# Half-precision rotated biases, a block-diagonal state tile and a new order at the chunk border of a state-space mixer

**Trace summary.** One profiled execution on the slowest core, in us unless ns is written; L12 is line 12 of the kernel. 1 busy time (PEld: TensorE's weight loads), 2 busy tenths in 40 slices (PEclk: granted clock), 3 DMA queues, 4 the chain that ended last, 5 costly groups with the idle time before them and its releaser, 6 DMA issues.

```text
span 5075.3 us, 124318 instructions
## 1 busy us (share of the span) xinstructions
PE 4842.7 (95%) x44960; PEld 3098.9 (61%) x44960; DVE 3812.8 (75%) x6810; ACT 3199.5 (63%) x7688; POOL 1431.7 (28%) x1163
## 2 busy tenths in 40 slices
PE   1999999999999999999999999999999999999999
PEld 0566666666666666666666666666666666666665
DVE  6777777777777777777777777777777777777775
ACT  2666666666666666666666666666666666656664
POOL 2222233222233222233222332222332222322223
PEclk9999999999999999999999999999999999999999
DMA  3000000000000000000000000000000000000000
GB/s 91 14 26 26 26 11 16 26 26 26 26 10 18 26 26 26 22 7 24 26 26 26 9 18 26 26 26 26 10 18 26 26 26 14 14 26 26 26 18 14
DMA packets 56821, 117.51 MB, mean 23 GB/s; under 512 B 5027, under 2 KB 5283, under 8 KB 55715
## 3 DMA queue, kind: packets, MB, share of 16 engines
q1 hardware_dynamic: 56422, 111.10, 6.6%
HBM read 77.52 MB, written 33.55 MB: 22 GB/s over the span
## 4 chain that ended last, share of the span: by engine, by line
PE 69%; DVE 16%; issue 7%; ACT 6%; DMA 1%; SPq 0%; DVEq 0%; ACTq 0%
PE bank L1002 23%; PE bank L1045 10%; PE bank L1125 6%; PE bank L1065 5%; PE bank L1073 5%; PE bank L1028 4%; PE bank L1176 4%; PE bank L1080 3%; PE bank L1189 2%; PE bank L1190 2%; PE bank L1094 2%; DVE bshare L976 2%; DVE arena L766 2%; DVE arena L750 1%; ACT arena_r L490 1%
## 5 line engine op out<-in xcount | busy, mean ns | idle before, releaser
L451 ACT ACTIVATE arena<-bank,gw 128x128 f32<-128x128 f32 x4096 | 1114.2, 383 | 660.1 <-PE bank L1028 659.3
L400 POOL TENSOR_TENSOR state<-state,dec 128x256 f32<-128x256 f32 x256 | 166.8, 652 | 2734.5 <-PE bank L1073 2734.5
L1002 PE MATMUL bank<-x_hi,w_hi 128*128 128x512 f16 x2304 | 882.6, 383 | 13.1 <-issue 8.6
L1002 PE MATMUL bank<-x_hi,w_lo 128*128 128x512 f16 x2304 | 875.6, 380 | 1.3 <-issue 1.3
L1002 PE MATMUL bank<-x_lo,w_hi 128*128 128x512 f16 x2304 | 875.8, 380 | 0.0
L766 DVE TENSOR_TENSOR arena<-bank,arena 128x512 f32<-128x512 f32 x1024 | 657.0, 683 | 108.8 <-PE bank L1045 108.8
L740 DVE TENSOR_TENSOR arena<-bank,cshare 128x512 f32<-128x512 f32 x512 | 353.9, 691 | 429.4 <-PE bank L1125 429.4
L1045 PE MATMUL bank<-arena 64*128 64x128 f32 x8192 | 594.9, 285 | 0.0
L1125 PE MATMUL bank<-trig_r,rot_r 98*128 98x512 f32 x1024 | 540.5, 533 | 32.5 <-ACT feat_t L637 23.6
L1045 PEld LDWEIGHTS bank<-arena 64*128 64x128 f32 x8192 | 496.9, 187 | 96.6 <-issue 64.2
L740 DVE TENSOR_TENSOR arena<-bank,bshare 128x512 f32<-128x512 f32 x512 | 353.6, 691 | 227.5 <-PE bank L1125 159.7
(11 more groups left out here) (165 smaller groups left out, 8704.4 us busy)
## 6 DMA issues: line engine op xcount, KB each, us to landing
xn<-in_u_dram SPq DMA_DIRECT2D x32, 1024.0 KB, 5.6
res<-in_u_dram SPq DMA_DIRECT2D x128, 256.0 KB, 3.0
out_dram<-res SPq DMA_DIRECT2D x128, 256.0 KB, 2.0
arena<-in_w_in_dram SPq DMA_DIRECT2D x4, 1216.0 KB, 9.1
wo<-in_w_out_dram SPq DMA_DIRECT2D x1, 2048.0 KB
rot<-in_mh_bias_dram SPq DMA_DIRECT2D x6, 256.0 KB
mh<-in_mh_bias_dram SPq DMA_DIRECT2D x1, 512.0 KB
bout_bc<-in_bout_dram SPq DMA_DIRECT2D x1, 256.0 KB
```

Of the source, the lines that this page charges most:

```text
L451: e = nc.scalar.activation(decay[:, i, j, b, q, :], dbank[j][:, (2 * q + b) * T:(2 * q + b + 1) * T], ACT.Exp, bias=gw[:, 2 * i + b, h:h + 1])
L1002: m = mm(bank[:, :], w[:, k, c0:c0 + P], x[:, k, :], start=(k == 0 and i == 0), stop=(k == KD - 1 and i == 2))
```

**Starting point.**

| what | value |
|---|---|
| time, median of 3 runs | 5072.57 us (5072.39 to 5073.87) |
| the profiled execution: its own time, its span | 5077.08 us, 5075.3 us |
| PE (TensorE) busy, granted clock | 95%, 0.997 of full speed |
| DVE (VectorE), ACT (ScalarE), POOL (GpSimd) busy | 75%, 63%, 28% |
| chain of work that ended last | PE 69%, DVE 16%, issue 7%, ACT 6% |
| L1125, rotation, 98x512, float32r | 1024 records, mean 533 ns |
| L1002, projection, 128x512, f16 | 3 x 2304 records, mean 380 to 383 ns |
| L1202, last step of `out_low`, 64x512 (L1201, the 128x512 one) | 128 records, mean 493 ns (395 ns) |
| L785, DVE update of the state, 128x256 | 256 records, mean 416 ns |
| L740, DVE `head`, two-operand add (L757, three-operand multiply) | 691 ns (743 ns) |
| L400, POOL fade of the state, 128x256 | 256 records, mean 652 ns |

**Computes.**

```python
Bm, Cm = rot(_rms(B_raw, Bn_w) + B_bias), rot(_rms(C_raw, Cn_w) + C_bias)   # cos and sin of per-token angles
a = g * exp(A * dt) + 0.5 * trap                                             # one decay per head and token
def step(h, inp):
    a_t, gb_t, c_t, x_t = inp
    h = a_t[:, :, None, None] * h + x_t[..., None] * gb_t[:, :, None, :]
    return h, einsum('bhpn,bhn->bhp', h, c_t) + D[None, :, None] * x_t
y = scan(step, ...) * silu(z)
out = u + y @ W_out.T + mlp(layernorm(u))
```

**Patch.** The rotated biases (`rot`), the cosines and sines (`trig`) and the selectors become f16. The biases are scaled by a power of two from their largest absolute value, found once before the loop, and `head` undoes the scale with a three-operand instruction. The split of the biases in two f16 parts is moved behind the start of the first chunk. The state tile becomes 64 columns wide for each pair of heads, with zeros off the two diagonal blocks; one matmul over 128 rows and 64 columns replaces two over 64 rows and 32 columns; the update of the state is two instructions of 64 partitions, and the fade covers twice the columns. `out_low`'s last matmul takes all 128 rows. In the last group `combine` comes after `scores`; `high_acc` moves behind `high_y`; the square for the norm of B and C moves ahead of an exponential and a logarithm.

```diff
 def main (ACT)
-                    else:
-                        high_acc(it)
...
                 nc.scalar.activation(lg, xb, ACT.Abs).then_inc(soft.sem, 1)
+                act.wait_ge(bc_mm.sem, bc_mm.at(n, 1))
+                act.wait_ge(ysum_ok.sem, ysum_ok.at(it, NG))
+                act.wait_ge(share.sem, share.at(n - 1, 5))
+                nc.scalar.activation(rms_a[:, :], gp0[:, :], ACT.Square, scale=ds_col).then_inc(sq_ok.sem, 1)
...
                 if outs:
                     high_y(it, range(NG // 2, NG))
+                    high_acc(it)
...
 def head (DVE)
-                nc.vector.tensor_tensor(dst[:, g % 2, q, :], bank[:, :], base[:, :], ALU.add).then_inc(head_ok.sem, 1)
+                nc.vector.scalar_tensor_tensor(out=dst[:, g % 2, q, :], in0=bank[:, :], scalar=bias_down, in1=base[:, :],
+                                               op0=ALU.mult, op1=ALU.add).then_inc(head_ok.sem, 1)
 def update_state (DVE)
-                s = state[:, 2 * g:2 * g + 2].rearrange("p q b d -> p (q b d)")
-                nc.vector.tensor_tensor(s, gp1[:, 0:256], s, ALU.add).then_inc(state_ok.sem, 1)
+                for j in range(2):
+                    r = slice(DS * j, DS * j + DS)
+                    s = state[r, 2 * g:2 * g + 2, :, HD * j:HD * j + HD].rearrange("p q b d -> p (q b) d")
+                    m = nc.vector.tensor_tensor(s, gp1[r, 0:256].rearrange("p (c d) -> p c d", d=HD), s, ALU.add)
+                m.then_inc(state_ok.sem, 1)
 def main (DVE)
-                    combine(it, g, 0)
                     if g + 1 < NG:
+                        combine(it, g, 0)
                         for j in hidden_units(g):
                             hidden(it, j)
                         head(it, g + 1, 1, 0)
                     scores(it, 2 * g + 2)
+                    if g + 1 == NG:
+                        combine(it, g, 0)
 def fade (POOL)
-                    d = dec[:, :, 2 * g:2 * g + 2].rearrange("p b q -> p q b").unsqueeze(3).broadcast_to([P, 2, NB, HD])
+                    d = dec[:, :, 2 * g:2 * g + 2].rearrange("p b q -> p q b").unsqueeze(3).broadcast_to([P, 2, NB, 2 * HD])
 def outputs (PE)
-                    for h in range(HG):
-                        q, j = h // 2, h % 2
+                    for q in range(2):
                         tok = 2 * i + b
-                        rows = slice(HD * h, HD * h + HD)
-                        r = slice(DS * j, DS * j + DS)
-                        m = mm(ybank[i][rows, 256 + b * T:256 + (b + 1) * T], state[r, 2 * g + q, tok, :],
-                               ch[r, g % 2, q, tok * T:(tok + 1) * T], start=True, stop=True, skip_group_check=True)
+                        rows = slice(2 * HD * q, 2 * HD * q + 2 * HD)
+                        m = mm(ybank[i][rows, 256 + b * T:256 + (b + 1) * T], state[:, 2 * g + q, tok, :],
+                               ch[:, g % 2, q, tok * T:(tok + 1) * T], start=True, stop=True, skip_group_check=True)
 def rotate (PE)
-                mm(head_bank(g, q, which)[:, :], rot_r[0:NR, which, 2 * pair:2 * pair + 2, :].rearrange("p j n -> p (j n)"),
-                   trig_r[0:NR, :], start=True, stop=True).then_inc(rot_mm.sem, 1)
+                mm(head_bank(g, q, which)[:, :], rot[0:NR, which, 2 * pair:2 * pair + 2, :].rearrange("p j n -> p (j n)"),
+                   trig[0:NR, :], start=True, stop=True).then_inc(rot_mm.sem, 1)
 def out_low (PE)
-                mm(bank[:, :], acc_r[r, h, cols], wf_r[r, :], start=False, stop=True).then_inc(out_mm.sem, 1)
+                mm(bank[:, :], acc_r[:, h, cols], wf_r[:, :], start=False, stop=True).then_inc(out_mm.sem, 1)
```

More of the change, by code:

```diff
@@ L50 @@
 A_LEAST = 1e-18
+BIAS_EXP = 10
 STAIR, RISE = 13, 38
@@ L147, in mixer @@
         cst = sb("cst", [P, N_KEEP])
-        sel_r = sb("sel_r", [P, 2, P], F32R)
+        sel_h = sb("sel_h", [P, 2, P], F16)
         pc = sb("pc", [P, N_PCOLS])
@@ L151, in mixer @@
         mh = sb("mh", [NF, NH, DS])
-        rot, rot_r = sb_both("rot", [P, 2, NH, DS])
-        trig_r = sb("trig_r", [P, TOK], F32R)
+        rot = sb("rot", [P, 2, NH, DS], F16)
+        trig = sb("trig_h", [P, TOK], F16)
         pick = sb("pick", [P, NH, P], BF16)
@@ L157, in mixer @@
         ones = sb("ones", [NH, T])
-        scales = sb("scales", [P, 16])
+        scales = sb("scales", [P, 22])
         xn = sb("xn", [P, NB, DM])
@@ L194, in mixer @@
         fs = feat[0:NF, :].rearrange("p (b c) -> p b c", b=NB)
-        state = sb("state", [P, NH // 2, NB, HD])
+        state = sb("state", [P, NH // 2, NB, 2 * HD])
         res = sb("res", [P, 2, DM])
@@ L235, in mixer @@
         hi_done, lo_done, mh_done = sem("hi_done"), sem("lo_done"), sem("mh_done")
-        rot_masked, rot_rounded, rot_part, rot_done = sem("rot_masked"), sem("rot_rounded"), sem("rot_part"), sem("rot_done")
+        rot_masked, rot_max, rot_allmax, rot_scaled = sem("rot_masked"), sem("rot_max"), sem("rot_allmax"), sem("rot_scaled")
+        rot_rounded, rot_part, rot_done = sem("rot_rounded"), sem("rot_part"), sem("rot_done")
         wo_hi_done, wo_lo_done = sem("wo_hi_done"), sem("wo_lo_done")
@@ L285, in mixer @@
         stage = [arena[:, k * WCOLS:(k + 1) * WCOLS] for k in range(KD)]
-        rot_tmp = arena_r[:, 0:2 * NH * DS]
+        rot_raw = arena[0:NR, 0:2 * NH * DS]
+        rot_hi = arena[0:NR, 2 * NH * DS:4 * NH * DS]
+        rot_of = rot[0:NR].rearrange("p w h n -> p (w h n)")
+        bias_up, bias_down, bias_part = scales[:, 19:20], scales[:, 20:21], scales[:, 21:22]
         block = ctx.enter_context(nc.Block())
@@ L302, in _ @@
             sp.dma_start(mh[0:DS, :, :], mh_bias[1:2, 0].broadcast_to([DS, NH, DS])).then_inc(loaded, 16)
[L303 to L307, removed]
             sp.dma_start(wo[:, :, :], w_out.rearrange("(k p) n -> p k n", p=P)).then_inc(loaded, 16)
@@ L336, in tail @@
                     load_u(1)
+                    sp.wait_ge(lo_done, KD)
+                    into = rot_raw.rearrange("p (w h n) -> p w h n", w=2, h=NH)
+                    for copy in range(3):
+                        for swapped in range(2):
+                            r = 2 * ROPE * copy + ROPE * swapped
+                            sp.dma_start(into[r:r + ROPE], mh_bias[swapped:swapped + 1].broadcast_to([ROPE, 2, NH, DS])).then_inc(rot_in, 16)
+                    sp.dma_start(into[96:NR], mh_bias[1:2].broadcast_to([NR - 96, 2, NH, DS])).then_inc(rot_in, 16)
                     return
@@ L365, in _ @@
                                     ALU.add).then_inc(mh_done, 1)
[L368 to L371, removed]
             pool.wait_ge(wo_hi_done, 2)
@@ L411, in tail @@
                     pool.wait_ge(st_zero, 1)
+                    pool.wait_ge(rot_in, 16 * 7)
+                    by_head = rot_raw.rearrange("p (h n) -> p h n", n=DS)
+                    nc.gpsimd.tensor_tensor(by_head, by_head, const("rmask", slice(0, NR)).unsqueeze(1).broadcast_to([NR, 2 * NH, DS]),
+                                            ALU.mult).then_inc(rot_masked, 1)
+                    pool.wait_ge(rot_max, 2)
+                    nc.gpsimd.partition_all_reduce(scales[:, 17:18], scales[:, 16:17], P, RMAX).then_inc(rot_allmax, 1)
                 else:
@@ L428, in _ @@
             nc.scalar.activation(wf_hi[:, :], wf[:, :], ACT.Copy).then_inc(wo_hi_done, 1)
-            act.wait_ge(rot_masked, 1)
-            act.wait_ge(lo_done, KD)
-            nc.scalar.activation(rot_tmp[0:NR, :], rot[0:NR].rearrange("p w h n -> p (w h n)"), ACT.Copy).then_inc(rot_rounded, 1)
             def norm(n):
@@ L569, in tail @@
                 act.wait_ge(rot_mm.sem, rot_mm.at(it, 4 * NG))
-                nc.scalar.activation(trig_r[DS:DS + 2 * ROPE, :], feat[DS:DS + 2 * ROPE, :], ACT.Copy).then_inc(trig_hi.sem, 1)
-                nc.scalar.activation(trig_r[0:2 * ROPE, :], feat[DS:DS + 2 * ROPE, :], ACT.Copy).then_inc(trig_hi.sem, 1)
+                nc.scalar.activation(trig[DS:DS + 2 * ROPE, :], feat[DS:DS + 2 * ROPE, :], ACT.Copy).then_inc(trig_hi.sem, 1)
+                nc.scalar.activation(trig[0:2 * ROPE, :], feat[DS:DS + 2 * ROPE, :], ACT.Copy).then_inc(trig_hi.sem, 1)
                 nc.scalar.activation(tr2, cA[64:96, :], ACT.Exp, scale=scales[64:96, 1:2]).then_inc(trap_e.sem, 1)
@@ L615, in tail @@
                 x_out(n, 0)
+                if not outs:
+                    act.wait_ge(rot_scaled, 3)
+                    nc.scalar.activation(rot_of, rot_raw, ACT.Copy, scale=bias_up[0:NR]).then_inc(rot_rounded, 1)
             def tables(it):
@@ L691, in _ @@
             half = slice(0, DS)
-            nc.vector.tensor_copy(sel_r[half, 0, :], const("selcos", half)).then_inc(ind_ready, 1)
-            nc.vector.tensor_copy(sel_r[half, 1, :], const("selsin", half)).then_inc(ind_ready, 1)
-            nc.vector.tensor_scalar(trig_r[96:128, :], stage[3][96:128, 0:TOK], 0.0, 1.0, ALU.mult, ALU.add).then_inc(ind_ready, 1)
```

(36 more changed lines are left out.)

**Predicted.** TensorE, busy for 95% of the span at full clock, was taken to bound the kernel. Terms 55 + 0 + 13 + 40 - 10 = 98 us gained gave 4975 us, range 4915 to 5040 us with 8 chances in 10.

**Effect.** Change in run time: -0.6%.

The changed kernel takes 5042.71 us (median of 4 runs, 5040.59 to 5044.94) against 5073.22 us for the kernel before in the same runs: a ratio of 0.994, 95% interval 0.9922 to 0.9957. The gain is clear of noise, but it is 30.5 us where 98 us were forecast. The profiled execution spans 5039.2 us, 36 us less than before.

What follows compares the result with a forecast made beforehand.

Steps and rivals of the forecast that it cites:

- TensorE's own steps: TensorE's matmul work: f16 rotations 55 us gained, state matmuls 0, last output-projection matmul on all 128 rows 13 us.
- the account of the waits and of the clock: Waits at the chunk border to give 40 us, VectorE's added work to cost 10 us; no clock loss was priced.
- GpSimd's fade doubles, with room: GpSimd's fade of the state, twice as wide, was expected to fit in GpSimd's spare time; no cost was counted.
- Most hides: VectorE, busy 75%: about 159 us of added state updates and dearer head adds would mostly hide, costing 10 us.
- The state's matmuls: State step on TensorE: half as many instructions with half the overlap is a wash, counted as 0 us.
- The comparison with the 97x64 tile: State step priced from eight records of a nearly equal tile, 0.65 us, against sixteen 64x32 records filling 0.57 us.
- The rotation: Rotation matmuls from float32r to f16: 0.47 to 0.39 us, 1024 times, 82 us; counted 55 us for pipeline overlap.
- The 128-row matmul: Last matmul of the output projection on all 128 rows: 493 to 395 ns, 128 times, 13 us gained.
- The new order: Chunk border: reordering attacks three TensorE waits of 33.9, 20.2 and 19.8 us, 74 us together; 40 us counted as gained.
- Part comes back as waits further down: Chunk border: ScalarE and VectorE's chain shortens less than TensorE, so of 74 us of waits only 40 us counted.
- about even: Setup before the loop: expected to take about as long as before, with no gain or loss counted.

**Why the prediction was wrong in size.**

The direction was right; 98 us were forecast and 30.5 us measured, 5042.71 us in place of 4975 us. The main cause is shown: the change let two losses in that the forecast did not have. One is GpSimd's fade of the state, which since the change starts ahead of a short VectorE multiply and holds it in every chunk: TensorE waits 33.5 us for what hangs on it, where it waited 0.6 us. The other is the clock of TensorE, which falls to half at 21 of the 31 chunk borders. With the fade started a little later and the idle stretch filled with unused matmuls the kernel took 4975.94 us, a ratio of 0.9805 [0.9789, 0.9821] against 0.994 for the change as it stands. These 68 us are as much as the forecast missed by, but that is partly luck: some of them the kernel before was losing already (its two normalisations in that place took 1.59 us in place of the 1.00 us that they take undisturbed), and other terms were off both ways.

Added up from the traces, TensorE's own steps became about 63 us shorter, where 68 us were forecast: the rotations 43 us, the 128-row matmul about 30 us, the state's matmuls 10 us the other way. What failed is the account of the waits and of the clock, put at 40 less 10, that is 30 us gained. About 72 us of waits went, but about 84 us of others came (32.9 us for the gate, 32.2 us ahead of the feature transposes, 11.2 us for x_lo, 7 us elsewhere), and the clock's falls took about 29 us more than before. With 7 us won in the setup that makes about 29 us, close to the 30.5 us measured.

- **"GpSimd's fade doubles, with room" was the step that failed: a cost put at 0 with no reason but GpSimd's own room.** GpSimd had room (30% busy after), but its instruction holds VectorE. A multiply of 128x4 elements, both inputs in SBUF, took 0.16 us before and 1.03 us after; it ends with the fade. It stands ahead of the gate (the factor silu(z)), and TensorE now waits 33.5 us for the gate, which had cost it 0.6 us. When the fade and what GpSimd does behind it wait until VectorE is through, with all work left in, the time falls to 4990.43 us, a ratio of 0.9831, some 55 us under the change, and no wait for the gate is left. The kernel before had escaped by 0.04 us: its multiply started just ahead of the fade. That start matters more than the doubling: with the old state tile and the old fade put back, the multiply still started 0.04 us behind, was held for 0.61 us in all, and TensorE waited 20.7 us for the gate; the double width added the other 12.8 us. The Trainium skill, page "SBUF — State Buffer", section "SBUF: two separate sides", says that a GpSimd instruction that reads SBUF and a VectorE one with two SBUF inputs share a port pair as an exclusive lock, kept by whichever starts first for its whole length. This case agrees: 0.16 us when VectorE starts first, 1.03 us when the fade does.

- **"Most hides" for VectorE's added work was nearly right.** The second state update (418 ns, 512 instead of 256 instructions) and the dearer head adds (746 to 750 ns after 691 ns) are on the chip about as priced, some 166 us of work against 159 us. With the fade moved and all this work kept, no wait for the gate is left, so this work by itself was not what TensorE waited for there. But a head add stands ahead of the held multiply, and by the traces its 0.05 us more are a little over half of the 0.08 us by which the multiply slipped behind the fade.

- **The state's matmuls: forecast 0, measured a small loss.** Sixteen records filled 0.57 us, eight wider ones fill 0.59 us: 0.02 us times 512 is 10 us. The comparison with the 97x64 tile was the right one. But the tile's whole price was left out, since it also widens the fade: with the old tile alone put back the kernel took 5012.16 us (ratio 0.9874), 33 us less than with the new one.

- **The rotation: forecast 55 us, about 43 us by the trace.** A group of four rotations became 0.15 us shorter with two state steps that cost 0.04 us more, so 0.19 us for four; over the 896 rotations inside the groups that is 43 us (46 us by the groups without a wait, which became 0.16 us shorter). The 0.47 and 0.39 us durations of single matmuls overstated it (82 us), and taking a third off was right in direction.

- **The 128-row matmul: forecast 13 us, about 30 us by the trace.** Its busy time fell as forecast (63.2 to 50.3 us), but read from start to start its neighbours gained too: the step ahead of it took 0.33 us before and 0.23 us after, and where another projection follows at once, its own took 0.42 and then 0.23 us. About 12 us are at the two places of each chunk where nothing is waited for; the rest sits right ahead of waits at the border, where it buys nothing by itself.

- **The new order: forecast 40 us of 74 us, measured 26 us, give or take 10.** With the old order put back the kernel took 5072.3 us, a ratio of 0.9992 against 0.994. "Part comes back as waits further down" was right: 38.4 us ahead of the feature transposes (6.2 us before) and 11.2 us for x_lo. What the forecast did not have is that these waits, gathered in one place, cost clock. After waits of 1.12 and 0.77 us the granted clock falls to the 1.2 GHz level, and eight matmuls take about 3.7 us in place of 2.2 us, at 21 of 31 borders (one before). With five unused matmuls in the first wait the clock falls at no border and the kernel takes 5021.87 us, a ratio of 0.9896: 22 us. The Trainium skill, page "TensorE: Matmul & The Clock Gate", section "HAM oscillation — how this bites in real kernels", tells of a kernel whose TensorE waits between bursts and starts each burst at half clock; the falls here, chunk after chunk, agree in kind.

- **The setup: forecast "about even", by the trace a small gain.** The first feature transposes start at 120.9 us in place of 136.5 us, and the first chunk takes 163.4 us in place of 155.1 us, where TensorE now waits 4.9 us for the rotated biases and 3.3 us for the state: 7 us in all.

What stays open is why 10 of the 31 borders keep the full clock with the same waits (with the fade moved and the same waits in total, 38.6 and 24.0 us, the falls came at every second border, 15 in all), and how the 26 us of the order split over its three moves; none of them was tried alone.

**What to carry to other kernels.**

Before a GpSimd instruction is made longer, or anything ahead of it or of its neighbours on VectorE is changed, look in the timeline at what VectorE runs beside it: short instructions between two SBUF tiles that start a few hundredths of a microsecond ahead are a danger, and the hold shows up as a longer instruction, not as idle time. When an order is changed to take waits away from the busiest engine, ask which chain bounds that stretch, for the waits then gather at its end; on TensorE they may cost the clock as well, and matmuls that nobody reads can be cheaper than the idle time. Fewer and larger matmuls gained nothing here, where the small ones already ran beside each other; price a matmul by the starts of its neighbours, not by its own duration.

**What the runs showed of the hardware.**

- A GpSimd multiply of 128x512 elements holds a VectorE multiply of 128x4 elements for up to 0.87 us (1.03 us in place of 0.16 us); 0.08 to 0.09 us in the start decided whether it did. A fade of 128x256 elements held it to 0.61 us.
- Two VectorE normalisations of 128x512 elements took 1.00 us with nothing on GpSimd beside them, 1.77 us beside a GpSimd instruction of 128x512 elements (x_t times a column).
- Two waits of 1.12 and 0.77 us with a little work between them were followed by a granted clock of 0.57 over the next 4 us; with the first one filled, the second alone was not, at any of 31 borders.
- Eight float32 records of a 128x64 tile last 0.59 us, sixteen of 64x32 tiles 0.57 us.
- A float32r matmul over 64 rows between matmuls over 128 rows has a mean of 493 ns, over 128 rows 393 ns, and the step ahead of it lasts 0.33 us from start to start in place of 0.23 us.
